# A cross-attention and mixture-of-experts kernel: queries and keys projected compactly, wide rows made from them by 0/1 weights

## The chip, the cores and the metric

The kernel runs on one core of one Trainium2 chip. The metric is the device time of one execution in microseconds. Engines are named as in the profile: PE (TensorE), DVE (VectorE), ACT (ScalarE), POOL (GpSimd), SP (SyncE, which here only issues DMAs).

## What is computed

The input is 64 batches of 128 tokens of 128 features, with 120 context tokens for each batch. A layer of cross-attention with 16 heads of 8 features comes first, then a feed-forward layer of 8 experts of which each token uses two.

```python
q = (q_in @ Wq + bq).reshape(bs, q_len, h, d).transpose(0, 2, 1, 3)
k = (k_in @ Wk + bk).reshape(bs, k_len, h, d).transpose(0, 2, 1, 3)
v = (v_in @ Wv + bv).reshape(bs, k_len, h, d).transpose(0, 2, 1, 3)
score = jnp.einsum('bhqd,bhkd->bhqk', q, k) / jnp.sqrt(jnp.float32(d))
score = jnp.where(mask, jnp.float32(-1e+30), score)
attn = jax.nn.softmax(score, axis=-1)
out = jnp.einsum('bhqk,bhkd->bhqd', attn, v).transpose(0, 2, 1, 3).reshape(bs, q_len, DIM)
...
x = x + _L0_xattn_ref(_layernorm(x, axis=-1), ctx_1024, ctx_1024, mask_BxS2_bf0, ...)
x = x + _L0_ffn_ref(_layernorm(x, axis=-1), L0_ffn_Wr, L0_ffn_W1, L0_ffn_b1, L0_ffn_W2, L0_ffn_b2)
```

## The kernel before

All work is written out by hand: one instruction stream for each engine, with semaphores between them. The attention goes over 32 chunks of two batches. A function `slot(s, n)` on each engine does one turn of a software pipeline, in which several chunks are at different stages: chunk s has its attention weighed, chunk s+1 is projected and has its row maxima taken, chunk s+2 is transposed and split, and the tokens of earlier chunks are routed and scattered. The first and last slots are written out, those between are a loop of two slots. After the attention 39 tiles of 512 tokens go through the experts, which the change does not touch.

Products are made in pairs of 32-bit halves: a value is rounded to the matmul's number form (its upper half), and the remainder is the lower half. Each head owns 32 rows ("wide rows") for its 8 features: 8 of upper half, 8 of lower half, 8 of one of them again, and three rows for the maximum and the mask. Four heads make a group of 128 rows; there are four groups.

For one chunk the path around the change is this:

- PE, `project` (L1080): four units u = 0 to 3, two of keys and two of queries. A unit makes the wide rows of two groups in one PSUM bank, `wide[u % 3]`, by 2 x 4 matmuls of 256 columns (L1098, L1099, L1100, and L1102 or L1104 for bias, mask and ones).
- ACT, `halve` (L953, L962), copies the upper halves out to `part`; DVE, `unsplit` (L591, L601), subtracts `part` from the bank and so writes `ks` or `qs`. The release `w_free` of a unit comes from DVE.
- SP copies `ks` to `kb` and `qs` to `qb` with four DMAs each (L347), spread out by heads.
- PE, `by_query` (L1132, L1138), makes the scores of a group by query, u = 0 to 7; DVE, `best` (L603, L606), takes their row maxima. The eight share the three `wide` banks in turn.
- PE transposes the maxima (L1254), DVE splits them (L782, L784, `negm`), SP puts them as rows into `qb` (L353, semaphore `mrow`).
- In the next slot PE, `by_key` (L1141, L1148), makes the scores less the maximum by key, t = 0 to 7; ACT, `exponentials` (L964, L969), takes the exponential; PE, `weigh` (L1151, L1158), multiplies by the values. A step t of PE's slot is weigh(t), by_key(t + 2), then other work of that step.

DVE also runs a Newton iteration for two layer norms (`newton`, L616 to L626) between the maxima, with tiny instructions of 128x4. POOL splits the transposed inputs of chunk s+2 into halves (L478, L480), adds a bias (L470) and issues the scatter DMAs (L504). Each engine takes its stream in the order written.

Of the kernel before, what the change touches and what calls it, by code (L numbers as in the profile page):

```python
# [14 lines left out]
F32 = mybir.dt.float32  # L15
F32R = mybir.dt.float32r
# [31 lines left out]
def moe_attention(nc, x, ctx, mask, Wq, bq, Wk, bk, Wv, bv, Wo, bo, Wr, W1, b1, W2, b2, out):  # L48
# [6 lines left out]
    HI2, MHI, MLO, MSK = 16, 24, 25, 26  # L55
# [16 lines left out]
    with ExitStack() as st:  # L72
# [13 lines left out]
        part = [sb(f"part{k}", [P, 2 * N2], F32R) for k in range(2)]  # L86
# [15 lines left out]
        wq3 = [sb(f"wq{k}", [P, G, J, R], F32R) for k in ("hi", "lo")]  # L102
        wk3 = [sb(f"wk{k}", [P, G, J, R], F32R) for k in ("hi", "lo")]
        wst = [o[:].rearrange("p g (j r) -> p g j r", j=J) for o in ots]
        wraw = sb("wraw", [P, 4, D])
        brow = sb("brow", [3, 2, D])
        bst = [p[0:3].rearrange("p g (j r) -> p g j r", j=J) for p in pt_all]
        augw = part[0][0:3, :].rearrange("p (g j r) -> p g j r", g=G, j=J)
        aug = [sb(f"aug{k}", [P, G, J, R], F32R) for k in "qk"]
# [4 lines left out]
        keep = sb("keep", [3, 1])  # L114
        rowsel = [sb(f"rowsel{k}", [P, 1]) for k in "qk"]
# [89 lines left out]
        wst_zero, wst_done, wst_hi, vs_zero = sem("wst_zero"), sem("wst_done"), sem("wst_hi"), sem("vs_zero")  # L205
# [4 lines left out]
        w_full, w_part, w_free = sem("w_full"), sem("w_part"), sem("w_free")  # L210
# [70 lines left out]
        def _(sp):  # L281
# [7 lines left out]
            for k, b in enumerate((bq, bk)):  # L289
                sp.dma_start(brow[:, k, :], b.rearrange("(a n) -> a n", a=1).to_broadcast([3, D])).then_inc(w_in, 16)  # L290
# [21 lines left out]
            def slot(s, n):  # L312
# [7 lines left out]
                if exists(n, 2):  # L320

                    c = s + 2
                    if n is None or n >= 0:
                        sp.wait_ge(w_full, s.count(12, 4))
# [105 lines left out]
        def _(pool):  # L430
# [30 lines left out]
            def slot(s, n):  # L461
# [10 lines left out]
                if exists(n, 2):  # L472
# [3 lines left out]
                    if n is None or n >= 0:  # L476
                        alone(pool, w_full, s.count(12, 4))
# [64 lines left out]
        def _(dve):  # L542
# [39 lines left out]
            def slot(s, n):  # L582
# [3 lines left out]
                if exists(n, 1) and (n is None or n >= 1):  # L586

                    dve.wait_ge(b_full, s.count(8))
                    dve.wait_ge(pv_done, s.count(8))

                def unsplit(u):  # L591

                    dve.wait_ge(w_part, c.count(4, u + 1))
                    gs = slice(2 * (u % 2), 2 * (u % 2) + 2)
                    if u < 2:
                        views = ks[k][:, gs, :], *(w[:, 0:2 * KW].rearrange("p (g n) -> p g n", g=2)[:, :, 0:K2]
# [754 lines left out]
```

## Time and profile before

| | before |
|---|---|
| median of 3 runs | 1068.34 us (1066.48 to 1073.95) |
| the profiled execution: its time, its span | 1073.02 us, 1071.2 us |
| PE busy, and its weight loads | 832.1 us (78%), 584.1 us (55%) |
| DVE busy | 777.6 us (73%) |
| ACT, POOL busy | 540.1 us (50%), 485.9 us (45%) |
| mean granted TensorE clock | 0.922 of full speed |

Busy shares are means over stages with different limits. The attention fills the span from about 35 us to 680 us, the experts the rest. A row of the timeline gives start, duration, engine, line, operation and tiles, and in brackets how long the engine was idle before it and what ended that.

### The profile page before, as it was taken

What the parts mean: (1) busy time and instruction counts of PE and PEld (TensorE: products, weight loads), DVE (VectorE), ACT (ScalarE), POOL (GpSimd) and SP (SyncE); (2) the same over time, 40 slices, a digit from 0 to 9 for tenths busy, and PEclk for the clock granted to TensorE, in tenths of its full rate; (3) what the DMA queues carried; (4) which work ended last, traced back from release to release, by engine and by line L of the source; (5) the groups of instructions that cost most, each with busy time, mean ns of one, the idle gap of its engine ahead of it and who ended that gap; (6) DMA issues with size and microseconds to landing.
All of it is one profiled execution on the core that took longest, in us unless ns stands there. A gap on an engine that the chain in (4) does not pass through costs nothing.

```text
span 1071.2 us, 23998 instructions
## 1 busy us (share of the span) xinstructions
PE 832.1 (78%) x5926; PEld 584.1 (55%) x5926; DVE 777.6 (73%) x2536; ACT 540.1 (50%) x1001; POOL 485.9 (45%) x705
## 2 busy tenths in 40 slices
PE   0587989898988989898998888149888888888700
PEld 0454666565656666565666654036666666666500
DVE  8865888888888888888888776626566665656525
ACT  1143555455555545555555443037777776767500
POOL 6222334343443434343343553704667666756620
PEclk9888999999999999999999886569999999999955
DMA  1234324233332423333232454366666666656359
GB/s 46 53 106 122 98 63 104 70 98 78 84 93 72 102 62 97 78 94 83 76 101 68 139 144 130 132 206 187 212 203 209 194 214 192 216 178 199 108 160 310
DMA packets 154718, 138.82 MB, mean 130 GB/s; under 512 B 25742, under 2 KB 122363, under 8 KB 153660
## 3 DMA queue, kind: packets, MB, share of 16 engines
q1 hardware_dynamic: 137148, 117.15, 38.9%
q0 software_dynamic: 9088, 17.07, 4.6%
q10 hardware_dynamic: 8448, 4.20, 1.3%
q8 instruction: 14, 0.23, 0.1%
q14 instruction: 20, 0.16, 0.0%
HBM read 72.61 MB, written 33.92 MB: 99 GB/s over the span
## 4 chain that ended last, share of the span: by engine, by line
PE 37%; DVE 21%; issue 14%; DMA 12%; SPq 6%; POOL 4%; ACT 4%; DVEq 1%; POOLq 1%; ACTq 0%
DVE mx L606 5%; PE bank L1148 5%; DMA b2tile<-bsb 4%; PE bank L1158 4%; POOL yd L536 4%; PE bank L1138 3%; DVE vyy L623 3%; PE bank L1098 3%; PE bank L1121 3%; PE bank L1100 2%; PE bank L1099 2%; DMA wsp<-yd 2%; DMA kb<-ks 2%; PE bank L1262 1%; DVE rows L709 1%
## 5 line engine op out<-in xcount | busy, mean ns | idle before, releaser
L536 POOL DMA_INDIRECT yd<-vs,idn x156 | 162.1, 1039 | 107.6 <-DVE vs L914 70.2
L969 ACT ACTIVATE pt<-bank 120x512 f32<-120x512 f32 x256 | 145.6, 596 | 106.3 <-PE bank L1148 105.7
L504 POOL DMA_INDIRECT xd<-rows,posi x128 | 126.6, 989 | 159.1 <-DVE posi L685 123.4
L894 DVE TENSOR_TENSOR qb<-hid,qb 128x512 fp32r<-128x512 f32 x156 | 108.1, 694 | 113.1 <-ACT hid L1054 112.7
L606 DVE TENSOR_REDUCE mx<-bank 128x4 f32<-128x480 f32 x256 | 161.0, 650 | 12.3 <-PE bank L1138 12.3
L1051 ACT ACTIVATE qb<-bank,b1tile 128x512 fp32r<-128x512 f32 x156 | 107.7, 690 | 76.8 <-PE bank L1313 71.1
L1138 PE MATMUL bank<-kb,qs 128*128 128x480 f32 x256 | 104.7, 455 | 46.4 <-DVE mx L606 33.9
L1148 PE MATMUL bank<-qb,ks 128*120 128x512 f32 x256 | 123.0, 501 | 6.7 <-DMA qb<-negm 6.6
L1158 PE MATMUL bank<-pt,vs 120*32 120x128 f32 x2048 | 114.0, 296 | 3.5 <-ACT pt L969 1.6
L1054 ACT ACTIVATE hid<-bank,b1tile 128x512 f32<-128x512 f32 x156 | 106.6, 683 | 0.0
L1138 PEld LDWEIGHTS bank<-kb,qs 128*128 128x128 f32 x256 | 48.7, 200 | 88.1 <-DVE mx L606 66.8
L1296 PE MATMUL bank<-qb,kb 128*128 128x512 f32 x156 | 71.6, 459 | 29.9 <-DMA b2tile<-bsb 24.1
L494 POOL TENSOR_SCALAR rows<-rows 128x256 f32<-128x256 f32 x32 | 13.2, 411 | 143.1 <-DVE rows L709 143.1
L962 ACT ACTIVATE part<-bank,rowselq 128x512 fp32r<-128x512 f32 x64 | 44.1, 688 | 62.3 <-PE bank L1104 62.3
L1148 PEld LDWEIGHTS bank<-qb,ks 128*120 128x120 f32 x256 | 45.2, 187 | 53.4 <-issue 32.8
L601 DVE TENSOR_TENSOR qs<-bank,part 128x512 fp32r<-128x512 f32 x64 | 44.2, 691 | 35.5 <-ACT part L962 33.1
L1158 PEld LDWEIGHTS bank<-pt,vs 120*32 120x32 f32 x2048 | 41.4, 110 | 51.9 <-issue 22.3
L962 ACT ACTIVATE part<-bank,rowselk 128x480 fp32r<-128x480 f32 x64 | 42.4, 662 | 46.8 <-PE bank L1102 45.8
L1311 PE MATMUL bank<-kb 128*128 128x512 f32 x156 | 62.6, 401 | 1.7 <-DMA b1tile<-bsb 1.6
L1313 PE MATMUL bank<-kb 128*128 128x512 f32 x156 | 62.2, 399 | 0.0
L1299 PE MATMUL bank<-qb,kb 128*128 128x512 f32 x156 | 61.6, 395 | 0.0
L1312 PE MATMUL bank<-kb 128*128 128x512 f32 x156 | 61.5, 394 | 0.0
(192 smaller groups left out, 2046.1 us busy)
## 6 DMA issues: line engine op xcount, KB each, us to landing
kb<-wd SPq DMA_DIRECT2D x78, 512.0 KB, 5.0
qb<-qs SPq DMA_DIRECT2D x128, 128.0 KB, 2.4
kb<-ks SPq DMA_DIRECT2D x128, 120.0 KB
rows<-xd SPq DMA_DIRECT2D x39, 264.0 KB
wd<-wsp SPq DMA_DIRECT2D x8, 1024.0 KB, 4.9
xres<-in_x SPq DMA_DIRECT2D x32, 128.0 KB, 2.2
hid<-in_L_ffn_W SPq DMA_DIRECT2D x16, 256.0 KB, 5.3
pt<-yd SPq DMA_DIRECT2D x16, 256.0 KB, 5.5
```

What stands on the lines that cost most here:

```text
L504: g.indirect_dma_start(xd, bass.IndirectOffsetOnAxis(ap=posi[r.parity][:, bk:bk + 1], axis=0), rows[r.parity][:, bk // 2, bk % 2, :], None ...
L536: g.indirect_dma_start(yd, bass.IndirectOffsetOnAxis(ap=idn[k][:, j:j + 1], axis=0), yrow[k][:, j, :], None, bounds_check=2 * NTOK - 1, oo ...
L606: v.tensor_reduce(mx[:, b, gg, :], wide[(4 + u) % 3][:, 0:J * KL].rearrange("p (j k) -> p j k", j=J), op=ALU.max, axis=AX.X).then_inc(w_fr ...
L894: v.tensor_tensor(hhl[:, 1, c, :], hid[:, c % 2, :], hhl[:, 0, c, :], ALU.subtract).then_inc(h_lo, 1)
L962: a.activation(dst, src, ACT.Identity, scale=rowsel[1 - u // 2][:, 0:1]).then_inc(w_part, 1)
L969: a.activation(pt[t % NP][:].rearrange("p j q -> p (j q)"), scores[t % 2][0:KL, :], ACT.Exp, scale=SCALE).then_inc(exp_done, 1)
L1051: a.activation(hhl[:, 0, c, :], bank[c][:, :], ACT.Gelu, bias=bias).then_inc(h_hi, 1)
L1054: a.activation(hid[:, c % 2, :], bank[c][:, :], ACT.Gelu, bias=bias).then_inc(h_val, 1)
L1138: t_.matmul(wide[(4 + u) % 3][:, 0:J * KL].rearrange("p (j k) -> p j k", j=J), qs[c.parity][:, b, g, :], kb[c.parity][:, g, :, b * KL:(b + ...
L1148: t_.matmul(scores[t % 2][0:KL, :].rearrange("p (j q) -> p j q", j=J), ks[s.parity][:, g, b * KL:(b + 1) * KL], qb[s.parity][:, b, g, :, : ...
L1158: last = t_.matmul(heads[R * j:R * j + R, g * S:(g + 1) * S], vs[s.parity][:, b, G * g + j, :], pt[t % NP][:, j, :], start=True, stop=True ...
L1296: t_.matmul(y[:, :], w[:, 0, 1, cs], hhl[:, 0, c, :], start=c == 0, stop=False)
```

## The change

The queries and keys of a chunk are now projected to their plain 128 features (no wide rows) in one bank, `wide[2]`, by eight matmuls, in the slot before the one that needs them. ACT rounds this compact result to its upper half (`comp[0]`, new function `upper_qk`), DVE takes the remainder (`comp[1]`, `lower_qk`). In the next slot the wide rows are made by `spread`: matmuls of the two halves with 0/1 weights `selq`, `selk`, which put features and halves where a head's rows need them. They come out with upper and lower halves apart, so ACT writes `ks` and `qs` at once (`rows_out`), and `halve`, `unsplit` and `part` are gone. A key unit takes 6 matmuls where it took 8, a query unit 4 where it took 8. The eight `by_query` results use the banks in the order BQ, since one bank is lent to the compact projection; `by_query(7)` is written one step later.

```diff
+    BQ = (1, 2, 0, 1, 2, 0, 1, 0)
...
-                        sp.wait_ge(w_free, c.count(12, ready))
+                        sp.wait_ge(unit_free, c.count(4, ready))
...
-                def unsplit(u):
-                    dve.wait_ge(w_part, c.count(4, u + 1))
...
-                    v.tensor_tensor(*views, ALU.subtract).then_inc(w_free, 1)
+                def lower_qk():
...
+                    f = s + 2
+                    dve.wait_ge(comp_hi, f.count(1, 1))
...
+                    v.tensor_tensor(comp[1][:, :], wide[2][:, :], comp[0][:, :], ALU.subtract).then_inc(comp_lo, 1)
...
                 for u in range(8):
+                    if u == 7:
+                        lower_qk()
                     if exists(n, 1):
                         best(u)
...
+            def upper_qk(s, n):
+                f = s + 2
+                act.wait_ge(comp_full, f.count(1, 1))
...
+                a.activation(comp[0][:, :], wide[2][:, :], ACT.Copy).then_inc(comp_hi, 1)
+            def rows_out(c, u, n):
+                act.wait_ge(unit_full, c.count(4, u + 1))
...
-                        halve(c, t + 1, n)
+                        rows_out(c, t + 1, n)
+                    if t == 5 and exists(n, 2):
+                        upper_qk(s, n)
...
+            def project(s, n):
+                f = s + 2
...
+                    pe.wait_ge(w_free, (s + 1).count(8, 5))
+                pe.wait_ge(hl_done, f.count(1, 1))
+                for (hi, lo), cols, add in ((wq2, slice(0, N2), bias[0]), (wk2, slice(N2, N2 + KW), bias[1])):
+                    dst = wide[2][:, cols]
+                    t_.matmul(dst, hi[:, :], xcTh[k][:, cols], start=True, stop=False)
+                    t_.matmul(dst, hi[:, :], xcTl[k][:, cols], start=False, stop=False)
+                    t_.matmul(dst, lo[:, :], xcTh[k][:, cols], start=False, stop=False)
+                    last = t_.matmul(dst, add[:, :], ones2[:, :], start=False, stop=True)
...
+                    t_.matmul(dst, hi, comp[0][:, cols], start=True, stop=False)
+                    last = t_.matmul(dst, lo, comp[1][:, cols], start=False, stop=u >= 2)
...
+                if u < 3:
+                    pe.wait_ge(unit_free, c.count(4, max(u + 2, 3)))
+                else:
+                    pe.wait_ge(w_free, c.count(8, u - (2 if u < 7 else 1)))
...
-                    if exists(n, 1) and 2 <= t < 6:
-                        by_query(c, 2 * t - 4, n)
-                        by_query(c, 2 * t - 3, n)
+                    if exists(n, 1) and 2 <= t < 7:
+                        for u in ((0, 1), (2, 3), (4, 5), (6,), (7,))[t - 2]:
+                            by_query(c, u, n)
+                    if exists(n, 2) and t == 5:
+                        project(s, n)
```

The set-up on DVE and ACT changes with it: the wide weights and bias rows (operations on 128x512 and 3x512 tiles) give way to compact ones of 128x128 and 2x128 and to the copies that make the 0/1 weights.

On PE, at the end of a slot of the unrolled part (steps t = 5 and 6), this stood before: the last two score matmuls by query (L1138), the transposed head outputs (`on`), the sixth weighing (L1158).

```order
L1148 MATMUL bank<-qb,ks 120x512
L1138 MATMUL bank<-kb,qs 128x480 x2
L1126 MATMUL bank<-ident,on 128x128
L1158 MATMUL bank<-pt,vs 32x128 x4
L1242 MATMUL bank<-ident,rows 128x128 x2
L1130 MATMUL bank<-wraw,onT 128x128
L1158 MATMUL bank<-pt,vs 32x128 x4
L1254 MATMUL bank<-ident,mx 32x128
```

Now (line numbers of the changed kernel; L1129 is `by_query`, L1149 `weigh`, L1069 to L1072 the compact projection) the same place reads as follows, from by_query(6) to by_query(7).

```order
L1129 MATMUL bank<-kb,qs 128x480
L1069 MATMUL bank<-xcTh,wqhi 128x256
L1070 MATMUL bank<-xcTl,wqhi 128x256
L1071 MATMUL bank<-xcTh,wqlo 128x256
L1072 MATMUL bank<-ones,biasq 128x256
L1069 MATMUL bank<-xcTh,wkhi 128x256
L1070 MATMUL bank<-xcTl,wkhi 128x256
L1071 MATMUL bank<-xcTh,wklo 128x256
L1072 MATMUL bank<-ones,biask 128x256
L1114 MATMUL bank<-ident,on 128x128
L1149 MATMUL bank<-pt,vs 32x128 x4
L1129 MATMUL bank<-kb,qs 128x480
```

by_query(7) has moved behind the projection, the transpose of `on` and weigh(6).

On ACT, in the second half of the same slot, this stood before: the copy of the head outputs (`ots`), then three exponentials (5, 6 and 7).

```order
L1022 ACTIVATE ots<-bank 128x512
L969 ACTIVATE pt<-bank 120x512 x3
L1030 ACTIVATE onT<-bank 128x128
L1011 ACTIVATE x2s<-bank 128x256
L1022 ACTIVATE ots<-bank 128x512
```

Now the copy of the compact result (`comphi`, L927) stands between exponential 5 and exponential 6.

```order
L1000 ACTIVATE ots<-bank 128x512
L945 ACTIVATE pt<-bank 120x512
L927 ACTIVATE comphi<-bank 128x512
L945 ACTIVATE pt<-bank 120x512 x2
L1008 ACTIVATE onT<-bank 128x128
L989 ACTIVATE x2s<-bank 128x256
L1000 ACTIVATE ots<-bank 128x512
```

Exponentials 6 and 7 have moved behind a copy that waits for PE's projection.

## Rows read from the trace of the kernel before

**Rows 1.** Line L784 (end of the maxima's split) by stretches, with first and last start.
```profile
L784 DVE SCALAR_TENSOR_TENSOR negm<-bank,negm x6: 278/278/279, 52.6 to 157.0; 32x128 fp32r<-32x128 f32 x6
...
L784 DVE SCALAR_TENSOR_TENSOR negm<-bank,negm x5: 278/278/279, 566.7 to 650.5; 32x128 fp32r<-32x128 f32 x5
```

**Rows 2.** Busy time by window: PE, PEld, DVE, ACT, POOL (instructions), clock, DMA, GB/s.
```profile
306.35:324.83 18.48, 16.64 (x148) 11.30 (x147) 16.30 (x67) 9.88 (x20) 7.51 (x11) 1.00 0.33 85
```

**Rows 3.** Timeline of one slot, from the split maxima to the first scores by key.
```profile
306.07 0.28 DVE L784 SCALAR_TENSOR_TENSOR negm<-bank,negm 32x128 fp32r<-32x128 f32 x1
309.26 0.73 PE L1148 MATMUL bank<-qb,ks 128*120 128x512 f32 x2 [0.22 <-DMA qb<-negm]
```

**Rows 4.** Timeline of the same slot: query unit 2 and what ACT does then.
```profile
310.80 0.50 PE L1148 MATMUL bank<-qb,ks 128*120 128x512 f32 x1
311.13 0.28 PE L1098 MATMUL bank<-xcTh,wqhi 128*128 128x256 f32 x1
312.27 0.69 ACT L962 ACTIVATE part<-bank,rowselq 128x512 fp32r<-128x512 f32 x1 [1.40 <-PE bank L1104]
312.86 0.59 ACT L969 ACTIVATE pt<-bank 120x512 f32<-120x512 f32 x1
```

**Rows 5.** Timeline of the same slot: POOL's split, and DVE up to the second maximum.
```profile
314.86 0.58 ACT L1003 ACTIVATE xcT<-bank 128x496 f32<-128x496 f32 x1
315.68 0.62 POOL L478 TENSOR_SCALAR xcTh<-xcT 128x512 fp32r<-128x512 f32 x1 [1.00 <-ACT xcT L1003]
316.46 1.28 POOL L480 TENSOR_TENSOR xcTl<-xcT,xcTh 128x512 fp32r<-128x512 f32 x1 [0.16 <-POOL xcTh L478]
316.80 0.96 DVE L623 TENSOR_TENSOR vyy<-yy,nve 128x4 f32<-128x4 f32 x1
317.91 0.64 DVE L606 TENSOR_REDUCE mx<-bank 128x4 f32<-128x480 f32 x1
```

**Rows 6.** Timeline of the same slot: its last maxima, exponential 6, and the transposed maxima.
```profile
318.32 0.60 ACT L969 ACTIVATE pt<-bank 120x512 f32<-120x512 f32 x1 [0.52 <-PE bank L1148]
318.61 0.19 PEld L1138 LDWEIGHTS bank<-kb,qs 128*128 128x128 f32 x1 [0.64 <-DVE mx L606]
321.00 0.65 DVE L606 TENSOR_REDUCE mx<-bank 128x4 f32<-128x480 f32 x1
322.08 1.78 DVE L606 TENSOR_REDUCE mx<-bank 128x4 f32<-128x480 f32 x3
323.92 0.28 PE L1254 MATMUL bank<-ident,mx 128*32 128x128 f32 x1 [0.31 <-DVE mx L606]
325.04 0.19 PEld L1098 LDWEIGHTS bank<-xcTh,wkhi 128*128 128x128 f32 x1 [0.18 <-issue]
326.31 0.67 ACT L962 ACTIVATE part<-bank,rowselk 128x480 fp32r<-128x480 f32 x1 [0.19 <-PE bank L1102]
```

**Rows 7.** Exponentials, weighing, and the first maximum behind a by-query matmul (timeline, two slots).
```profile
45.59 0.92 PE L1138 MATMUL bank<-kb,qs 128*128 128x480 f32 x3 [2.94 <-DMA kb<-ks]
46.12 0.66 DVE L606 TENSOR_REDUCE mx<-bank 128x4 f32<-128x480 f32 x1 [1.93 <-PE bank L1138]
...
309.79 1.09 ACT L969 ACTIVATE pt<-bank 120x512 f32<-120x512 f32 x2
310.44 0.43 PE L1158 MATMUL bank<-pt,vs 120*32 120x128 f32 x8
```

**Rows 8.** Line L1039, an ACT copy of 128x512 out of PSUM: min/median/max ns.
```profile
L1039 ACT ACTIVATE kb<-bank x39: 597/598/692, 710.4 to 998.1; 128x512 fp32r<-128x512 f32 x39
```

**Rows 9.** Busy time by window, an early slot; columns as in rows 2.
```profile
102.00:104.00 2.00, 0.34 (x2) 0.28 (x2) 1.21 (x6) 0.63 (x2) 0.00 (x0) 1.00 0.52 209
...
106.00:108.00 2.00, 2.00 (x13) 1.72 (x15) 0.37 (x5) 0.00 (x0) 0.00 (x0) 0.50 0.88 239
```

**Rows 10.** Timeline of the start: the end of the set-up, and the first projection.
```profile
34.41 0.15 DVE L862 COPY wrT<-bank 128x8 f32<-128x8 f32 x1
35.95 0.55 PE L1098 MATMUL bank<-xcTh,wkhi 128*128 128x256 f32 x1 [8.01 <-DMA augx<-maskd]
```

More of the change, by code:

```diff
@@ L85, in moe_attention @@
         xcTl = [sb(f"xcTl{k}", [P, N2 + KW], F32R) for k in range(2)]
-        part = [sb(f"part{k}", [P, 2 * N2], F32R) for k in range(2)]
+        comp = [sb(f"comp{k}", [P, N2 + KW], F32R) for k in ("hi", "lo")]
         qs = [sb(f"qs{k}", [P, 2, G, S], F32R) for k in range(2)]
@@ L715, in slot @@
                 route(0)
[L716 to L721 removed]
+                route(1)
                 route(2)
@@ L814, in _ @@
             v.tensor_copy(maskf[:, :], masku[:, :]).then_inc(mask_f, 1)
-            for k in range(4):
-                put(v.memset(bst[k][:], 0.0))
-            put(v.memset(ones2[:].bitcast(F32), 0.0))
-            for k in range(2):
-                put(v.memset(augx[k][:].bitcast(F32), 0.0))
-                put(v.memset(aug[k][:].bitcast(F32), 0.0))
+            for t in (ones2, *bias, augk, *selq, *selk, augx[0], augx[1]):
+                put(v.memset(t[:].bitcast(F32), 0.0))
+            dve.wait_ge(ident_done, 2)
+            put(v.tensor_reduce(qcol[:, :], ident[:, MSK:P:R], op=ALU.add, axis=AX.X))
             settle()
@@ L1094, in project, with spread @@
+            def spread(c, u, n):
+                if u == 0:
+                    pe.wait_ge(comp_lo, c.count(1, 1))
+                    pe.wait_ge(mask_row[c.parity], c.uses(16))
+                    if n != -1:
+                        pe.wait_ge(w_free, c.count(8))
+                if u == 3:
+                    pe.wait_ge(unit_free, c.count(4, 1))
+                halves, cols = ((selk, slice(N2, N2 + KW)), (selq, slice(0, N2)))[u // 2]
                 for gg in range(2):
                     g = 2 * (u % 2) + gg
-                    dst = wide[u % 3][:, gg * width:(gg + 1) * width]
+                    dst = wide[u % 3][:, gg * KW:(gg + 1) * KW]
@@ L1101, in project @@
                     if u < 2:
-                        last = t_.matmul(dst, am[:, g].rearrange("p j r -> p (j r)"), augx[k][:, :], start=False, stop=True)
-                    else:
-                        last = t_.matmul(dst, am[:, g].rearrange("p j r -> p (j r)"), ones2[:, :], start=False, stop=True)
-                last.then_inc(w_full, 1)
+                        last = t_.matmul(dst, augk[:].rearrange("p j r -> p (j r)"), augx[c.parity][:, :], start=False, stop=True)
+                last.then_inc(unit_full, 1)
@@ L1164, in slot @@
                 if exists(n, 1):
-                    project(c, 0, n)
+                    spread(c, 0, n)
                 if exists(n, -1):
@@ L1172, in slot @@
                 if exists(n, 1):
-                    project(c, 1, n)
+                    spread(c, 1, n)
                 if exists(n, -1):
@@ L1188, in slot @@
                     if exists(n, 1) and t in (0, 1):
-                        project(c, t + 2, n)
+                        spread(c, t + 2, n)
                         if t == 1:
@@ L1246, in slot @@
                     if exists(n, 1) and t == 7:
-                        pe.wait_ge(w_free, c.count(12, 12))
+                        pe.wait_ge(w_free, c.count(8, 8))
                         if n == -1:
```

144 lines of the change are left out of this document (51 added, 93 removed).

## The prediction

> **What bounds the kernel now.** I read the busy shares first, then the starts of one line that runs once a slot, then one slot of the timeline. Busy shares alone don't decide: in one slot of the steady part PE is busy 16.64 us of 18.48, DVE 16.30, ACT 9.88 [rows 2], so neither of the first two is full, and which of them ends last changes within the slot. The line that ends the split of the maxima (L784) sets the beat: 22 slots lie between 157.0 and 566.7, 18.62 us each, and the nine slots before and after these take 104.4 + 83.8 us, 20.9 us each [rows 1]. I cut a slot there and call that moment zero (306.35 in the slot shown).
>
> Walk once around the slot. At 2.91 us PE starts the scores by key; it had waited 0.22 us for the DMA of the maxima, so this DMA ends last there, not PE [rows 3]. Then PE is the chain: weighing, query units, values, transposes, up to the copy `xcT` on ACT, then POOL's two splits. DVE's tiny `vyy` (four elements a lane) starts at 316.80 and ends only at 317.76, together with POOL's second split (317.74), and the second maximum follows it at 317.91 [rows 5]. So the second maximum hangs on POOL, which hangs on `xcT`, which hangs on PE. From there DVE's maxima are the chain: the fifth ends at 321.65, the eighth at 323.86, and PE transposes them at 323.92 [rows 6], which is 2.27 us after the fifth. To the end of the split (324.83 [rows 2]) it takes another 0.91 us. Slot: 18.48.
>
> **What the change takes away.** On DVE four subtractions of about 0.66 us a slot, on ACT nothing (four copies of 0.66 to 0.69 us stay), on PE a net four matmuls of 256 columns: 32 before, now 8 compact, 12 for keys and 8 for queries. One such matmul costs 0.12 us: eight start and the last one ends (0.28 us) in the 1.14 us from 311.13 to ACT's 312.27 [rows 4]. What this is worth depends on the place:
>
> - Key units, two matmuls less each: PE reaches the scores by key 0.47 us earlier and waits there for the DMA [rows 3]. Worth nothing.
> - Query units, four less each, both between 2.91 us and `xcT`: 8 x 0.117 = 0.94 us. `xcT`, POOL's splits and the second maximum all come 0.94 us earlier. POOL allows it, since it had been idle 1.00 us when `xcT` released it [rows 5].
> - DVE's subtractions lie before the maxima, where DVE now waits. By themselves they are worth nothing more, since the second maximum goes by POOL.
> - The DMAs of `ks` start earlier too, as ACT releases them without DVE; they are no longer late anywhere in a steady slot.
>
> Gain: 0.94 us a slot, bounds 0 (if something holds POOL) and 1.00 (POOL's idle time).
>
> **What it adds.** The compact projection waits on PE for the fifth maximum (`w_free` 5, its bank), and the order of the streams hangs three things behind it that were free before. On ACT exponential 6 stands behind `upper_qk`; on PE by_query(7) stands behind weigh(6), and weigh(6) needs exponential 6. ACT does not step round a waiting instruction: in [rows 4] the exponential whose scores had ended at 311.30 started only at 312.86, behind the copy that waited for PE until 312.27. Before, exponential 6 ran at 318.32, before the fifth maximum had even begun [rows 6]. From the end E of the fifth maximum the new chain is:
>
> 1. PE starts 0.06 us after a maximum's end (318.55 to 318.61 [rows 5, 6]), and eight matmuls and the handover take 1.27 (325.04 to 326.31 [rows 6]): `upper_qk` starts at E + 1.33.
> 2. The copy is 128x512 out of PSUM. I take 0.60 [rows 8], at most 0.69 [rows 4]. The next exponential starts 0.5 after it (two take 1.09 where one takes 0.60 [rows 6, 7]) and ends 0.60 later: E + 2.43.
> 3. Weighing 6 starts 0.05 later (first exponential ends 310.39, weighing at 310.44 [rows 7]), and by_query(7) 0.36 behind it (the distance from 310.44 to 310.80, [rows 4, 7]): E + 2.84.
> 4. The maximum starts 0.53 after its matmul (45.59 to 46.12 [rows 7]) and takes 0.65: E + 4.02. PE still has to pass two transposes, one projection and weigh(7); I allow 0.1 for these. Transposed maxima: E + 4.10.
>
> Before it was E + 2.27, so the tail grows by 1.83 us. Beside it lies `lower_qk` on DVE, about 0.69 us: DVE has the norm and two maxima first, until about E + 1.8, waits for ACT until E + 2.0 and is done at E + 2.7, before by_query(7) is. Hidden, then; without that cover it would cost its 0.69. Bounds of the tail: 1.1 if only DVE's own order counted (copy, `lower_qk`, eighth maximum), 2.0 with the slower copy and a little more of queueing.
>
> **Sum.** A slot like the one shown: 18.48 - 0.94 + 1.83 = 19.37. Slots alternate a little before, their mean is 18.62; the new one should not, as the DMA bounds both kinds. So +0.75 x 22 = +16.5 us. Of the nine edge slots eight project; there weight traffic delays DMAs, so part of the gain can't come and the tail stays. Between 0.75 and 1.83 I take 1.3: +10. The set-up ends earlier (it ended at 34.41, the first projection began at 35.95 [rows 10]), but the first chunk now needs projection, copy and subtraction before its wide rows, about 3 us with PE at half clock there; I take 0, bounds -2 and +2. The experts don't change. The profiled execution took 1073.0, of which 1071.2 are span; 1073.0 + 26.5 = 1099.5. It lay 4.7 above the median of the runs, so I predict 1095. With the bounds taken one at a time, a steady slot changes by +0.02 (tail 1.1) to +1.69 (no gain), and this case runs from about 1069 (22 x 0.02, 8 x 0.3 at the edges, start -2) to 1122 (22 x 1.69, 8 x 1.9, start +2).
>
> **Rivals.**
> *Faster: DVE is the pace.* If DVE's own stream sets the beat, a slot loses four subtractions and gains one, 2.0 us; 31 slots give -62, so about 1006. For it: DVE is busy 88% of a slot [rows 2]. Against: for 9 of 18.5 us the chain runs without it, and the eighth maximum now waits for a matmul. It decides if the tail grows by less than 0.94. Chance 0.10. The Trainium skill (Perfetto Trace Analysis, Identifying the Most-Contended Engine) says that improving a kernel generally means improving the engine with the highest occupancy; read so, the change would land at this rival's time. The trace agrees on the occupancy, but shows the chain on other engines for half the slot.
> *Within 1%: DVE slips past POOL.* DVE will reach `vyy` about when POOL begins its second split. If `vyy` and the instructions up to the second maximum get through first, that maximum comes up to 0.9 earlier still and cancels the tail: +0 in steady slots, +5 or so at the edges, 1073. Against: three such instructions must pass, in a gap of 0.16 us [rows 5]. Chance 0.13.
> *Slower still: the clock.* PE now idles about 0.9 us for exponential 6, and before each set of scores by key. In the window at 102 us PE worked 0.34 of 2.00 us at full clock, and by 106 us it was granted half [rows 9], the 1.2 GHz level. If that happened in each slot, the query units and the projection (16 matmuls) would cost double, 1 to 2 us, about +46 on top: 1141. In the steady part the clock is 1.00 [rows 2], and 0.9 is less than that 1.66. Chance 0.10. The Trainium skill (TensorE: Matmul & The Clock Gate, HAM oscillation — how this bites in real kernels) tells of a loop that loses its clock in every round through a repeated wait; no steady slot of this trace shows that.
> My own case keeps 0.67.
>
> **How the numbers follow.** A measurement of this kernel can tell about 1%, or 11 us. Of my own case I put 0.03 within 1%, for a short tail. Slower by more than that: 0.64 + 0.10 = 0.74. Same: 0.13 + 0.03 = 0.16. Faster: 0.10. The range leaves out the faster rival and most of the clock's, 0.2 together: from 1067, just under my own case's low end and the rival at 1073, to 1122.
>
> **What would show it.** Starts of the maxima's split 19.4 us apart; the second maximum 10.6 us after zero where it was 11.56; exponential 6 starting 1.8 us after the fifth maximum's end and not before it; PE idle some 0.9 us before weigh(6); the transposed maxima 4.1 us after the fifth; DVE's `lower_qk` done before by_query(7). I am wrong if the copy on ACT turns out to wait for nothing (then the tail is short and the gain stays), if the second maximum does not move with `xcT`, or if the granted clock leaves 1.00 in the steady slots.

## The result, and the profile after

The changed kernel takes 1116.15 us (median of 10, 1106.23 to 1123.3), the kernel before beside it 1071.87 (10 runs): ratio 1.0396, interval 1.0365 to 1.0427. It is slower, as forecast, and inside the range; 1095 was forecast, 21 us less than came. The profiled execution took 1105.55 us, less than any of the ten. On the page, busy times of all engines, and of three groups busy time, mean and the idle time ahead of them with what ended it:

```profile
PE 837.3 (76%) x5798; PEld 592.8 (54%) x5798; DVE 717.0 (65%) x2433; ACT 541.5 (49%) x1027; POOL 487.8 (44%) x705
...
L602 DVE TENSOR_REDUCE mx<-bank 128x4 f32<-128x480 f32 x256 | 164.1, 652 | 87.8 <-PE bank L1129 87.8
...
L1149 PE MATMUL bank<-pt,vs 120*32 120x128 f32 x2048 | 112.4, 293 | 36.5 <-ACT pt L945 36.4
...
L927 ACT ACTIVATE comphi<-bank 128x512 fp32r<-128x512 f32 x32 | 19.1, 597 | 166.0 <-PE bank L1072 166.0
```

DVE has 61 us less to do than before, and the kernel is slower. The three waits show the new tail: ACT waits with its copy for the projection (L1072), the weighing (L1149) waits for the exponential, the maximum (L602) for its by-query product. Before, the weighing had waited 3.5 us in all and the maximum 12.3. The sums are not costs in themselves: ACT is idle for half of the span anyway.

The beat, as in [rows 1]: the line that ends the split of the maxima is now L773. First and last start of the first five, the next 22 and the last five:

```profile
L773 DVE SCALAR_TENSOR_TENSOR negm<-bank,negm x5: 279/279/279, 52.2 to 139.9; 32x128 fp32r<-32x128 f32 x5
...
L773 DVE SCALAR_TENSOR_TENSOR negm<-bank,negm x22: 278/278/279, 159.6 to 579.2; 32x128 fp32r<-32x128 f32 x22
...
L773 DVE SCALAR_TENSOR_TENSOR negm<-bank,negm x5: 278/278/279, 598.9 to 685.6; 32x128 fp32r<-32x128 f32 x5
```

The 22 steady slots run from 159.6 to 598.9: 439.3 us where [rows 1] gives 409.7, so +29.6. The nine others take 107.4 + 86.7 = 194.1 where they took 188.2: +5.9. The start moved by -0.4 (52.2 for 52.6), and what follows the last split takes 417.8 for 420.7: -2.9. Sum 32.2, which is 1103.4 - 1071.2, the two spans.

Three slots in a row by window, the first of them last (columns as in [rows 2]; the third number from the end is the granted clock):

```profile
319.29:338.61 19.32, 16.33 (x143) 10.91 (x142) 14.36 (x63) 10.01 (x21) 7.50 (x11) 1.00 0.31 82
338.61:359.09 20.48, 18.18 (x145) 12.56 (x144) 14.92 (x63) 10.03 (x21) 7.53 (x11) 0.92 0.30 77
...
299.60:319.29 19.69, 16.68 (x144) 11.15 (x145) 15.39 (x63) 10.20 (x21) 7.51 (x11) 1.00 0.29 80
```

Two things happen. With the clock at 1.00 a slot takes 19.32 or 19.69 us in turn, where before it took 18.48 or 18.76: 11 x (19.32 + 19.69) = 429.1, which is +19.4 of the +29.6. And 12 of the 22 run in part at half clock (0.90 to 0.94 over the slot): the other 10.2. Before, none did.

The timeline of the slot from 319.29, which is its zero, first around the second maximum:

```profile
326.84 0.58 ACT L981 ACTIVATE xcT<-bank 128x496 f32<-128x496 f32 x1
327.66 0.63 POOL L481 TENSOR_SCALAR xcTh<-xcT 128x512 fp32r<-128x512 f32 x1 [0.15 <-issue]
328.44 1.28 POOL L483 TENSOR_TENSOR xcTl<-xcT,xcTh 128x512 fp32r<-128x512 f32 x1 [0.16 <-POOL xcTh L481]
328.65 1.09 DVE L619 TENSOR_TENSOR vyy<-yy,nve 128x4 f32<-128x4 f32 x1
329.89 0.64 DVE L602 TENSOR_REDUCE mx<-bank 128x4 f32<-128x480 f32 x1
```

The second maximum starts 10.60 us after zero where it started 11.56 after ([rows 3, 5]): the gain is there. Then the end of the same slot:

```profile
332.98 0.65 DVE L602 TENSOR_REDUCE mx<-bank 128x4 f32<-128x480 f32 x1
333.69 0.39 PE L1069 MATMUL bank<-xcTh,wqhi 128*128 128x256 f32 x1 [0.32 <-DVE mx L602]
334.95 0.60 ACT L927 ACTIVATE comphi<-bank 128x512 fp32r<-128x512 f32 x1 [5.06 <-PE bank L1072]
335.44 1.08 ACT L945 ACTIVATE pt<-bank 120x512 f32<-120x512 f32 x2
335.68 0.69 DVE L597 TENSOR_TENSOR complo<-bank,comphi 128x512 fp32r<-128x512 f32 x1 [0.41 <-ACT comphi L927]
336.08 0.43 PE L1149 MATMUL bank<-pt,vs 120*32 120x128 f32 x8 [1.07 <-ACT pt L945]
336.44 0.48 PE L1129 MATMUL bank<-kb,qs 128*128 128x480 f32 x1
336.96 0.66 DVE L602 TENSOR_REDUCE mx<-bank 128x4 f32<-128x480 f32 x1 [0.59 <-PE bank L1129]
337.71 0.27 PE L1247 MATMUL bank<-ident,mx 128*32 128x128 f32 x1
```

The fifth maximum ends at 333.63. Projection, copy, exponential 6, weighing, by-query product, last maximum, each waits for the one before it, and the maxima are transposed 4.08 us after the fifth, where it had been 2.27 ([rows 6]).

The clock, in windows of TensorE's idle stretch and of the head of the next slot, at the end of the slot from 299.60 and of the one from 319.29:

```profile
315.60:316.60 1.00, 0.02 (x1) 0.00 (x0) 0.59 (x2) 1.00 (x3) 0.20 (x1) 1.00 0.00 0
...
319.40:321.40 2.00, 1.88 (x16) 1.67 (x15) 1.85 (x15) 0.76 (x3) 0.00 (x0) 1.00 0.06 15
335.00:336.00 1.00, 0.02 (x1) 0.00 (x0) 0.59 (x2) 1.00 (x3) 0.20 (x1) 1.00 0.00 0
338.90:340.90 2.00, 2.00 (x10) 2.00 (x10) 1.39 (x11) 0.61 (x2) 0.00 (x0) 0.50 0.07 16
```

The stretch without work is the same both times; behind one the clock stays, behind the other TensorE goes on at 0.50, the 1.2 GHz level, with 10 matmuls in two microseconds where it had 16.

### The profile page after: what moved, and what is told of

It reads as the page before. It is cut to its first block, busy times and chain, and to the rows that moved or that the text cites. A ratio compares the mean times of both kernels' runs of the same rounds, so it can differ in the third digit from the quotient of the medians.

```text
span 1103.4 us, 23448 instructions
## 1 busy us (share of the span) xinstructions
PE 837.3 (76%) x5798; PEld 592.8 (54%) x5798; DVE 717.0 (65%) x2433; ACT 541.5 (49%) x1027; POOL 487.8 (44%) x705
## 4 chain that ended last, share of the span: by engine, by line
PE 31%; DVE 17%; DMA 15%; issue 14%; SPq 11%; POOL 6%; ACT 4%; POOLq 1%; DVEq 0%; ACTq 0%
DMA kb<-ks 7%; POOL yd L539 5%; PE bank L1129 4%; DVE mx L602 4%; DMA b2tile<-bsb 4%; SPq L350 4%; PE bank L1149 4%; DVE vyy L619 3%; PE bank L1109 2%; PE bank L1139 2%; ACT pt L945 2%; PE bank L1089 2%; DMA qb<-negm 2%; PE bank L1090 2%; PE bank L1069 1%
## 5 line engine op out<-in xcount | busy, mean ns | idle before, releaser
L602 DVE TENSOR_REDUCE mx<-bank 128x4 f32<-128x480 f32 x256 | 164.1, 652 | 87.8 <-PE bank L1129 87.8
L945 ACT ACTIVATE pt<-bank 120x512 f32<-120x512 f32 x256 | 142.2, 597 | 18.0 <-PE bank L1139 17.8
L1149 PE MATMUL bank<-pt,vs 120*32 120x128 f32 x2048 | 112.4, 293 | 36.5 <-ACT pt L945 36.4
L1129 PE MATMUL bank<-kb,qs 128*128 128x480 f32 x256 | 103.7, 448 | 38.1 <-DMA kb<-ks 19.4
L1139 PE MATMUL bank<-qb,ks 128*120 128x512 f32 x256 | 120.6, 491 | 7.7 <-DMA qb<-negm 7.7
L927 ACT ACTIVATE comphi<-bank 128x512 fp32r<-128x512 f32 x32 | 19.1, 597 | 166.0 <-PE bank L1072 166.0
L1289 PE MATMUL bank<-qb,kb 128*128 128x512 f32 x156 | 71.2, 457 | 30.7 <-DMA b2tile<-bsb 29.8
L1129 PEld LDWEIGHTS bank<-kb,qs 128*128 128x128 f32 x256 | 47.6, 196 | 75.0 <-DVE mx L602 37.6
L1149 PEld LDWEIGHTS bank<-pt,vs 120*32 120x32 f32 x2048 | 41.1, 109 | 83.2 <-ACT pt L945 51.6
L1292 PE MATMUL bank<-qb,kb 128*128 128x512 f32 x156 | 61.5, 394 | 0.0
L1290 PE MATMUL bank<-qb,kb 128*128 128x512 f32 x156 | 61.2, 392 | 0.0
L937 ACT ACTIVATE qs<-bank,qcol 128x512 fp32r<-128x512 f32 x64 | 43.9, 688 | 31.1 <-PE bank L1090 28.8
```

Of the source, the lines that this page charges most:

```text
L602: v.tensor_reduce(mx[:, b, gg, :], wide[BQ[u]][:, 0:J * KL].rearrange("p (j k) -> p j k", j=J), op=ALU.max, axis=AX.X).then_inc(w_free, 1)
L945: a.activation(pt[t % NP][:].rearrange("p j q -> p (j q)"), scores[t % 2][0:KL, :], ACT.Exp, scale=SCALE).then_inc(exp_done, 1)
L1129: t_.matmul(wide[BQ[u]][:, 0:J * KL].rearrange("p (j k) -> p j k", j=J), qs[c.parity][:, b, g, :], kb[c.parity][:, g, :, b * KL:(b + 1) * ...
L1139: t_.matmul(scores[t % 2][0:KL, :].rearrange("p (j q) -> p j q", j=J), ks[s.parity][:, g, b * KL:(b + 1) * KL], qb[s.parity][:, b, g, :, : ...
L1149: last = t_.matmul(heads[R * j:R * j + R, g * S:(g + 1) * S], vs[s.parity][:, b, G * g + j, :], pt[t % NP][:, j, :], start=True, stop=True ...
L1289: t_.matmul(y[:, :], w[:, 0, 1, cs], hhl[:, 0, c, :], start=c == 0, stop=False)
```

## The experiments

The ratio is against the kernel before, run beside each kernel on the same chip. "Slot" is the mean of 22 steady slots in the one profile of each kernel, with the granted clock over them. They are the seventh to the 28th, one later than the 22 above, as the sixth still belongs to the edge in some of these kernels; for the kernel before and the change the mean is the same.

| kernel | slot, us | clock | time, us | ratio (interval) |
|---|---|---|---|---|
| before | 18.62 | 1.00 | 1069.84 to 1072.49 | 1 |
| the change | 19.97 | 0.95 | 1116.15 | 1.0396 (1.0365 to 1.0427) |
| e1, idle stretch filled | 19.51 | 1.00 | 1104.21 | 1.0284 (1.0237 to 1.0332) |
| e2, exponentials 6 and 7 ahead of the copy | 18.76 | 1.00 | 1084.22 | 1.0115 (1.0081 to 1.015) |
| e3, only the first chunk projected | 18.07 | 0.97 | 1050.85 | 0.9789 (0.9755 to 0.9823) |
| e4, projection early | 18.31 | 0.98 | 1064.29 | 0.9915 (0.9889 to 0.994) |
| e5, e4 with the subtraction late | 18.30 | 0.97 | 1060.39 | 0.991 (0.9883 to 0.9937) |
| e6, e5 filled | 18.40 | 0.99 | 1062.61 | 0.9937 (0.9913 to 0.9962) |
| e9, e4 with the subtraction in two | 17.90 | 1.00 | 1052.08 | 0.9806 (0.9771 to 0.9842) |
| e10, e4 filled | 18.14 | 1.00 | 1064.19 | 0.992 (0.9892 to 0.9948) |
| e7, e1 with shorter key units | 19.55 | 1.00 | 1103.70, one run | |
| e8, e1 with shorter query units | 19.22 | 1.00 | 1093.08, one run | |

**e1: is the clock's loss due to that idle stretch, and how large is it?**

```diff
                             pe.wait_ge(tx_taken, n + 3)
                         turn_on(s, 0)
+                        if exists(n, 2):
+                            k = s.parity
+                            for i in range(8):
+                                t_.matmul(small[0][:, 0:N2], wq2[0][:, :], xcTh[k][:, 0:N2], start=True, stop=True)
```

> One thing is added to the changed kernel: eight more matmuls of 256 columns with a weight that is in SBUF, behind the second turn of the normalised heads in each slot, into columns of a PSUM bank that are free there; nobody reads their result. They fill the roughly 1 us in which TensorE has nothing to do before the products of exponential 6, and do not stand on the chain from the fifth maximum to the last one. Theory A (the lengthened tail sets the slot, and on top of it that idle stretch costs a part of the clock in more than half of the steady slots): the granted clock stays 1.00 through the steady stretch, every steady slot takes 19.3 to 19.7 us, and the time falls from 1116 to about 1098 us beside a kernel before of 1072 (ratio 1.02 to 1.03). Theory B (the clock has nothing to do with that idle stretch): the granted clock of the steady stretch stays near 0.96 and the time stays within 5 us of 1116. Theory C (the clock is the whole loss and the tail costs nothing): the time falls to 1072 or below.

A pair of slots, and the stretch that was idle:

```profile
320.10:339.45 19.35, 17.11 (x151) 11.90 (x150) 14.52 (x64) 10.00 (x21) 7.51 (x11) 1.00 0.31 81
339.45:359.14 19.69, 17.63 (x152) 12.12 (x153) 15.32 (x63) 10.20 (x21) 7.53 (x11) 1.00 0.29 80
...
335.80:336.80 1.00, 1.00 (x9) 0.79 (x7) 0.60 (x2) 1.00 (x3) 0.20 (x1) 1.00 0.00 0
```

The clock is kept in all 22 and the slots are those of the changed kernel at full clock: theory A. TensorE does more work and the kernel is 12 us faster than the changed one (1116.15 to 1104.21). The rest of the loss, 2.8%, has nothing to do with the clock. It is 6 us more than expected, and most of that lies at the edges: the nine edge slots took 11.6 us more than before here, 5.9 in the profile of the change. The 12 us are of medians. The two profiled executions are only 0.8 us apart: e1's 22 steady slots are 10.1 us shorter, but its edges 5.7 and what follows the last split 3.9 us longer.

**e2: what does it cost that exponential 6 stands behind the copy?** The copy comes behind exponentials 6 and 7.

```diff
                     if t == 6:
                         exponentials(s, 7, n)
+                    if t == 6 and exists(n, 2):
+                        upper_qk(s, n)
                     if t in (1, 2) and exists(n, 1):
                         rows_out(c, t + 1, n)
-                    if t == 5 and exists(n, 2):
-                        upper_qk(s, n)
```

> Only the order on ScalarE is changed: the copy that makes the upper half of the compact rows comes behind exponentials 6 and 7 in each slot, where the change has it ahead of them. Theory A (the tail after the fifth maximum sets the slot; in it exponential 6 waits behind the copy, which waits for the projection): exponential 6 starts ahead of the fifth maximum's end, the products of exponential 6 and the last by-query product no longer wait for it, the transpose of the maxima comes about 3.4 us after the fifth maximum's end where it came 4.08 after, a steady slot takes about 18.7 us, TensorE's idle stretch is split in two and the clock is kept: about 1078 us (ratio 1.00 to 1.015). Theory B (the slot is set by the engines' added work, not by this order): slots stay at 19.3 us or longer, within 8 us of 1116.

One tail, the fifth maximum first:

```profile
325.72 0.65 DVE L602 TENSOR_REDUCE mx<-bank 128x4 f32<-128x480 f32 x1
...
325.93 0.60 ACT L945 ACTIVATE pt<-bank 120x512 f32<-120x512 f32 x1 [2.05 <-PE bank L1139]
...
327.66 0.60 ACT L927 ACTIVATE comphi<-bank 128x512 fp32r<-128x512 f32 x1 [1.14 <-PE bank L1072]
...
328.02 0.48 PE L1129 MATMUL bank<-kb,qs 128*128 128x480 f32 x1
...
328.40 0.69 DVE L597 TENSOR_TENSOR complo<-bank,comphi 128x512 fp32r<-128x512 f32 x1 [0.39 <-ACT comphi L927]
...
329.01 0.65 DVE L602 TENSOR_REDUCE mx<-bank 128x4 f32<-128x480 f32 x1
```

Exponential 6 runs beside the fifth maximum and the by-query product starts at 328.02. Now the subtraction is late: it holds the last maximum until 329.01. The slot falls from 19.51 to 18.76, so the order of two lines on ACT costs 0.75 us a slot. Theory A; the clock is kept in all 22 without a filler, with a stretch of 0.38 us without TensorE work at the slot's end where there were 1.07. The time is 6 us above what was expected, though the slots are not: here the nine edge slots took 7.3 us more than before.

**e3: the gain by itself.** Projection, copy and subtraction run only where `n == -2`, that is for the first chunk, and the wide rows of the later chunks are made from the first chunk's halves, so the outputs are those of wrong queries and keys.

> The compact projection and its two halves are made for the first chunk alone, and the wide rows of every later chunk are made from those (the projection, the copy and the subtraction of the later chunks are left out). What is left of the change is its gain: eight matmuls fewer at the head of the slot and two splits moved to GpSimd. Theory A (the gain of 0.94 us a slot is real and the tail of the projection takes it back and more): a steady slot takes about 17.7 us where the kernel before takes 18.6, the last maximum ends about 2.3 us after the fifth, the clock stays at 1.00, and the time is about 1045 us (ratio 0.97 to 0.98). Theory B (the loss is in the wide rows themselves, their waits or GpSimd's splits): the time stays above 1072.

```profile
260.76:278.42 17.66, 14.94 (x134) 9.92 (x133) 14.75 (x62) 9.62 (x20) 7.50 (x11) 1.00 0.33 89
242.65:260.76 18.11, 15.55 (x136) 10.32 (x137) 14.59 (x62) 9.82 (x20) 7.53 (x11) 1.00 0.31 87
```

At full clock the two kinds of slot take 17.66 and 18.11, mean 17.89: 0.73 less than before, where 0.94 was reckoned. Theory A, but the clock, expected at 1.00, fell in 6 of the 22 slots (0.97 over them); TensorE has a stretch of 0.93 us without work in each. The time is 1050.85 and not 1045. GpSimd's two splits are no part of this gain: they were there before ([rows 5]).

**e4: the bank lent three maxima earlier.** The by-query products 4 to 7 share two banks, and the projection goes out ahead of products 4 and 5 (the heads' turn moves with it):

```diff
-    BQ = (1, 2, 0, 1, 2, 0, 1, 0)
+    BQ = (1, 2, 0, 1, 0, 1, 0, 1)
...
-                    pe.wait_ge(w_free, (s + 1).count(8, 5))
+                    pe.wait_ge(w_free, (s + 1).count(8, 2))
...
-                    pe.wait_ge(w_free, c.count(8, u - (2 if u < 7 else 1)))
+                    pe.wait_ge(w_free, c.count(8, 1 if u == 3 else u - 1))
...
+                    if exists(n, 2) and t == 4:
+                        project(s, n)
...
                             by_query(c, u, n)
-                    if exists(n, 2) and t == 5:
-                        project(s, n)
```

> The bank that the compact projection borrows is freed three maxima earlier: the by-query products 4 to 7 use the other two wide banks in turn, and the projection is issued behind the third maximum, ahead of by-query products 4 and 5; the copy of its upper half then comes long before exponential 6, and the subtraction stays ahead of the last maximum. Theory A (what costs is that the projection waits for the fifth maximum): the copy and exponential 6 no longer stand between the fifth maximum and the last; the by-query products wait for their two banks in turn, which costs some tenths of a microsecond for each of the last four; a steady slot takes about 18.2 us, the clock is kept, and the time is about 1062 us (ratio 0.98 to 1.00). Theory B (two banks for four by-query products cost as much as the early projection gives): slots of 19 us and more, 1095 us or above.

```profile
304.44:322.45 18.01, 16.31 (x144) 11.05 (x143) 13.81 (x64) 10.21 (x21) 7.54 (x11) 1.00 0.33 87
```

The two kinds of slot take 18.0 and 18.3 us, and the change becomes a gain of 0.85%: theory A. The clock, expected to be kept, still fell in four of the 22 slots, where TensorE's stretch without work at the slot's end is 0.44 us. What is left in the tail is the subtraction, ahead of the last maximum:

```profile
319.80 0.49 PE L1129 MATMUL bank<-kb,qs 128*128 128x480 f32 x1
...
320.23 0.68 DVE L597 TENSOR_TENSOR complo<-bank,comphi 128x512 fp32r<-128x512 f32 x1
...
320.83 0.65 DVE L602 TENSOR_REDUCE mx<-bank 128x4 f32<-128x480 f32 x1
```

**e5 and e9: where the subtraction goes.** e5 moves all of it behind the split of the negated maxima; e9 leaves the key columns where they were and moves the query columns there, with a wait of their own ahead of the query units.

```diff
                     if u == 7:
-                        lower_qk()
+                        lower_qk(0)
...
                     v.scalar_tensor_tensor(negm[k][:, 1, :], nsrc, -1.0, negm[k][:, 0, :], ALU.mult, ALU.subtract).then_inc(nm_split, 1)
+                lower_qk(1)
```

> The kernel with the projection issued early (e4), with one thing more: the subtraction that makes the lower half of the compact rows comes on VectorE behind the two instructions that split the negated maxima, where it stood ahead of the last maximum (there it ends at 320.91, and the last by-query product, issued at 319.80, was ready some 0.4 us before). Theory A (whatever stands on VectorE between the fifth maximum and the negated maxima is on the path, and what stands behind them has until the wide key rows of the next slot, which have slack there): a steady slot takes about 17.7 us instead of 18.0 and 18.3, the second maximum of the next slot stays at 10.6, and the time is about 1053 us (ratio 0.98). Theory B (the wide key rows that wait for the subtraction are next on the path): the slot keeps its 18.0 us or grows, 1064 us or more.

> The kernel of e4 with the subtraction cut in two: the key columns ahead of the last maximum as before, the query columns behind the split of the negated maxima (the wide query rows wait for that second part). In e5 the whole subtraction behind the split left TensorE waiting some 0.7 us for its first wide key rows, and the clock fell in every second slot and oftener. Theory A (the key half alone, some 0.36 us, still ends before or soon after the last by-query product is ready, and TensorE has its key rows at once): slots of 17.75 and 18.05 us, the clock falls in no more slots than in e4, and the time is about 1055 us (ratio 0.985). Theory B (what was gained in the tail is given back at the head by the later query rows): slots stay at 18.0 and 18.3 us, 1062 us or more.

The end of a slot of e5 and the start of the next:

```profile
314.74 0.28 DVE L771 SCALAR_TENSOR_TENSOR negm<-bank,negm 32x128 fp32r<-32x128 f32 x1
314.95 0.69 DVE L597 TENSOR_TENSOR complo<-bank,comphi 128x512 fp32r<-128x512 f32 x1
...
315.86 0.56 PE L1088 MATMUL bank<-comphi,selkhi 128*128 128x256 f32 x1 [0.74 <-DVE complo L597]
```

In e5 both theories hold in part: the shorter kind of slot takes 17.71 us, 0.3 less than in e4, but the key rows now wait 0.74 us for the subtraction, and the clock fell in 6 of the 22 slots, in this next one too (0.91 over it, and 19.51 us long). (Six is fewer than the every second slot that the expectation of e9 gives.) Net, e5 is where e4 is. In e9 each half hides:

```profile
316.43 0.49 PE L1134 MATMUL bank<-kb,qs 128*128 128x480 f32 x1
316.86 0.41 DVE L599 TENSOR_TENSOR complo<-bank,comphi 128x256 fp32r<-128x256 f32 x1
...
317.19 0.65 DVE L604 TENSOR_REDUCE mx<-bank 128x4 f32<-128x480 f32 x1
...
318.52 0.28 DVE L775 SCALAR_TENSOR_TENSOR negm<-bank,negm 32x128 fp32r<-32x128 f32 x1
318.73 0.40 DVE L599 TENSOR_TENSOR complo<-bank,comphi 128x256 fp32r<-128x256 f32 x1
```

The slot is 17.90 us and the clock 1.00 in all 22: theory A. That is within 0.05 us the mean slot of e3 at full clock, which projects nothing, so little of the projection's cost is left. e9 beats both kernels, 1.9% below the one before.

**e6 and e10: a filler in the short idle stretch ahead of the transposed maxima**, in e5 and in e4.

```diff
+                    if exists(n, 0) and exists(n, 2) and t == 7:
+                        pe.wait_ge(w_free, c.count(8, 7))
+                        for i in range(3):
+                            t_.matmul(wide[0][:, 0:N2], wq2[0][:, :], xcTh[s.parity][:, 0:N2], start=True, stop=True)
                     if exists(n, 1) and t == 7:
```

> The kernel of e5 with three more matmuls of 256 columns, read by nobody, between the last products of the exponentials and the transpose of the maxima, in the stretch of some 0.4 us in which TensorE has nothing to do there. Theory A (the clock falls in those slots where TensorE ran idle at the slot's end): every steady slot has the granted clock 1.00, where e5 loses it in some as e4 did in five, and the time is 3 to 8 us below that of e5. Theory B (the short idle stretch has nothing to do with it): the same number of slots with a fallen clock as e5, within 3 us of it.

> The kernel of e4 with three matmuls of 256 columns, read by nobody, between the last products of the exponentials and the transpose of the maxima, where TensorE has nothing to do for 0.43 us (321.10 to 321.53). Theory A (the clock falls where TensorE ran idle at a slot's end, and three short matmuls fit into that stretch): no steady slot loses the clock, slots stay at 18.0 and 18.3 us, and the time is about 1059 us, 5 below e4. Theory B (they do not fit and push the transpose of the maxima, as in e6): the clock is kept, slots of 18.2 us and more, 1062 us or above.

A tail of e6:

```profile
315.41 0.66 DVE L602 TENSOR_REDUCE mx<-bank 128x4 f32<-128x480 f32 x1
...
316.10 0.61 PE L1241 MATMUL bank<-xcTh,wqhi 128*128 128x256 f32 x3
...
316.56 0.27 PE L1250 MATMUL bank<-ident,mx 128*32 128x128 f32 x1
```

In e6 the filler misses, and neither theory holds in full: the clock fell in 2 of the 22 slots, where 6 had been and theory A had none, and the time is within 3 us of e5's, as theory B has it. The last maximum ends at 316.07 and its transpose starts 0.49 us later, behind the filler, where e5 needs 0.09 (314.03 to 314.12): slots of 18.13 and some 18.5, and what the clock gives is lost again. The stretch in which the key rows wait for the subtraction has grown to some 0.9 to 1.2 us. In e10 it fits: slots of 18.0 and 18.3, clock 1.00 in all 22, as theory A has it. But the time didn't follow: 1064.19, where 1059 was expected and e4 took 1064.29. In the profiles the 22 slots of e10 are 3.6 us shorter (399.18 for 402.73), and what follows the last split is 3.5 us longer (425.4 for 421.9), though both kernels do the same there; that part took 420.7 before and 417.8 in the profile of the change. So e10 shows that here too the fall hangs on that idle stretch, and a price of four slots of 22 is too small to be seen in the whole time.

**e7 and e8: which of the wide rows pay.** In e1, the matmuls with the lower half are left out of the key units (e7) or of the query units (e8), four in each case; the keys or queries then lack that half.

> The kernel of e1 (the changed kernel with TensorE's idle stretch filled, clock 1.00 throughout), with the four matmuls with the lower half left out of the key rows, so the keys lack their lower half. Theory A (at the head of a slot the transfer of the maxima bounds the first by-key product, so key matmuls cost nothing there): the first by-key product stays 2.9 us behind the negated maxima and the slots stay at 19.3 and 19.7 us. Theory B (TensorE's own work bounds the head): four matmuls of 0.117 us less, 0.47 us less in each slot.

> The kernel of e1 with the four matmuls with the lower half left out of the query rows, so the queries lack their lower half. Theory A (the query matmuls stand ahead of the transposes of the next rows and contexts, on the chain over the copy and GpSimd's split to the second maximum): the split ends and the second maximum starts 0.47 us earlier (10.15 us behind the negated maxima where e1 has 10.6), and the slots take 18.85 and 19.2 us. Theory B (they are hidden like the key matmuls): 10.6 us, and slots of 19.3 and 19.7.

```profile
318.07:337.37 19.30, 16.67 (x147) 11.42 (x146) 14.45 (x64) 9.94 (x21) 7.48 (x11) 1.00 0.30 82
```

The slots of e7 are those of e1, 19.30 (this one) and 19.69: key matmuls are worth nothing, theory A. One slot in e7 lost the clock, hence 19.55 in the mean. In e8 the slots are 19.15 and 19.32, shorter by 0.20 and 0.37 where 0.47 was expected: theory A in direction, a half of it in size. Its timeline (zero is 313.70) shows why:

```profile
320.81 0.60 ACT L981 ACTIVATE xcT<-bank 128x496 f32<-128x496 f32 x1
321.06 0.88 POOL L473 TENSOR_TENSOR xres<-xres,bob 128x128 f32 x2
...
321.90 0.62 POOL L481 TENSOR_SCALAR xcTh<-xcT 128x512 fp32r<-128x512 f32 x1
...
324.13 0.64 DVE L602 TENSOR_REDUCE mx<-bank 128x4 f32<-128x480 f32 x1
```

`xcT` ends at 321.41, but POOL is still at the additions of L473 and begins its split at 321.90; the second maximum comes 10.43 us after zero. Query matmuls pay until POOL's own earlier work is the limit, which here is 1.13 us earlier than before.

## Why the prediction was right in sign and short in size

**The gain: right in place, a little large.** Key units were put at nothing, and e7 shows that. Query units were put at 0.94 us, and the second maximum came 0.96 us earlier; e8 shows that still fewer query matmuls bring it forward by only 0.17 us more, near the bound that was set, POOL's idle 1.00 us. In the slot as a whole 0.73 arrives (e3). Its fifth maximum is a full 0.94 us earlier, and 0.12 to 0.29 us is lost behind it. The trace of e3 shows where: from the fifth maximum's end to the eighth's it takes 2.31 us (2.21 before), and in the longer slots the transposed maxima come 0.25 us after the eighth (0.05 before), where TensorE's wait is put down to ACT's copy `x2s`. One small reading was off: the DMAs of `ks` are still late, by 0.18 us in the slot from 299.60, ahead of the first maximum.

**The tail: right, link by link.** E + 1.33 was reckoned for the copy, and it starts 1.32 after E; exponential 6 starts 1.81 after it (1.83), the by-query product 2.81 (2.84), the transposed maxima 4.08 (4.10; the two last terms, 4.02 and 0.1, make 4.12). The subtraction ends at 336.37, just before the by-query product starts. A slot like the one shown was to take 19.37 and takes 19.32. The experiments take it apart, in slots at full clock: 19.51 with all of it, 18.76 with the exponentials ahead of the copy (0.75 less), 18.14 with the bank lent earlier in place of that (e10, 1.37 less than all of it), 17.90 with the subtraction in two on top of the earlier bank (e9, 0.24 less), 17.89 without a projection.

**What failed in the sum: "the new one should not [alternate], as the DMA bounds both kinds."** Slots still alternate, 19.32 and 19.69. This is the first score by key in the longer slot from 299.60:

```profile
302.57 0.72 PE L1139 MATMUL bank<-qb,ks 128*120 128x512 f32 x2 [0.20 <-DMA qb<-negm]
```

It starts 2.97 us after that slot's zero, as in the longer slots before, and 2.91 in the shorter ones, before and after: up to there the kinds hardly differ. They part behind it: `xcT` ends at 9.09 and 9.37 us before, at 8.15 and 8.41 now. What parts them there is not shown. So the term is not +0.75 x 22 = +16.5 but +19.4. The slot worked out was one of the shorter kind, and should have been set against 18.48, not against the mean of both kinds.

**What failed in the mechanism: the clock.** The step was "In the steady part the clock is 1.00 [rows 2], and 0.9 is less than that 1.66". The idle stretch was foreseen (0.9, measured 1.07) and called harmless because the fall of [rows 9] came after more idle time (1.66 us); that a shorter stretch leaves the clock alone, no row showed. The rival was priced as all slots or none, at 0.10, and left out of the sum. It came in 12 of 22 slots, at 0.75 to 1.0 us each: 10.2 us in the profiled execution, 12 us between the medians of the change and of e1. The Trainium skill (TensorE: Matmul & The Clock Gate, A second HAM failure mode: psum-queue depth-cycling) tells of a kernel whose clock goes up and down because TensorE idles briefly between groups of matmuls. Here the trace agrees, with one such stretch of 1.07 us in a slot and a fallen clock in 12 of 22.

**The edges** were put at +10: +5.9 in this profile, +11.6 in that of e1. The size was about right; whether the filler or the single execution makes the difference of the two is not shown. The start was right (-0.4 for 0). In the profile, then, 26.5 + 2.9 + 10.2 - 4.1 - 0.4 - 2.9 = 32.2. **The step from profile to median** failed too: the profiled execution was taken to lie 4.7 above the median, from three runs. With ten it lies 1 above for the kernel before, and 10.6 below for the change, whose executions spread over 17 us with mean clocks of 0.893 to 0.912, the slower ones mostly at the lower clock. So of the 21 us between forecast and median only 6 lie in the profiled execution (1105.55 for 1099.5) and 15 in this step. No trace of a slower execution is kept; that the clock takes more of its slots is likely from these means and from e1, which keeps the clock and whose profiled execution lies 0.5 from its median, but not shown.

**The rivals.** DVE as the pace is refuted: 1.94 us a slot were taken off it (16.30 to 14.36) and the slot grew. The Trainium skill (Perfetto Trace Analysis, Identifying the Most-Contended Engine) would have the engine of the highest occupancy optimized first; here that did not pay, and e2 gains on the change by order alone, with the same work. DVE did not slip past POOL: `vyy` ends at 329.74, with POOL's split at 329.72, and so in all 22 slots. In three of e3's slots it did, with `vyy` through in 0.15 us, but the second instruction behind it then took 1.17 us and ended with POOL's split, and the slot was only 0.13 us shorter (17.53 for 17.66): a slip of `vyy` alone is not worth the 0.9 us that this rival had set. The clock was the rival that came true in part.

## What to carry to other kernels

When an edit lends a buffer from the middle of a chain, list what each engine's stream holds behind the borrower: here an exponential that had been ready stood behind a copy that waited, and this alone cost 0.75 us a slot. Lend the buffer early if others can take its turn, cut work on it where its two parts are needed at different times, and put each part where its engine waits anyway (e9: 1.9% faster from a change that was 4% slower). And where an edit makes TensorE idle once in a loop, price the clock by a share of the rounds, not as all or none.

## What the runs showed of the hardware that was not expected

With a stretch of 1.07 us without TensorE work in each slot, 12 of 22 slots ran in part at the 1.2 GHz level and the others did not, though the two stretches that are shown are alike to 0.01 us; the level fell when TensorE was at work again. Shorter stretches lost it too: 0.93 us in 6 of 22 slots (e3), 0.62 to 0.79 us in 6 (e5, ahead of the first key rows), 0.44 us in 4 (e4); with 0.38 us it fell in none (e2). Length alone does not decide: e6 has 0.9 to 1.2 us and lost it in only 2, and e8 has stretches of up to 0.85 us in the middle of its longer slots and lost it in none. What decides was not shown. With matmuls in the stretch that nobody reads, it fell in none (e1, e10). Work for nothing on TensorE made the kernel 12 us faster, by the medians of e1 and the change.

A VectorE instruction of 128x4 that meets POOL's second split ends with it: `vyy` takes 0.78 to 1.20 us in the 22 slots of the change and ends 0.02 us after the split in each, and 0.15 in the slots of e3 in which it passes first.
